# Causal self-attention of a decoder layer: three bf16 parts replaced by two fp32r parts, with another order of the work

### What is the reference?

```python
x = x + _L0_attn_ref(_layernorm(x, axis=-1), L0_attn_w_qkv, L0_attn_w_out, L0_attn_b_out)
...
qkv = jnp.einsum('btc,fc->btf', x, w_qkv)
q, k, v = jnp.split(qkv, 3, axis=-1)
...
att = jnp.einsum('bhqd,bhkd->bhqk', q, k) * D ** (-0.5)
causal = jnp.tril(jnp.ones((T, T), dtype=bool))
att = jnp.where(causal[None, None], att, jnp.float32(-jnp.inf))
att = jax.nn.softmax(att, axis=-1)
out = jnp.einsum('bhqk,bhkd->bhqd', att, v)
```

### What was edited?

- Queries and keys are split into two fp32r parts instead of three bf16 parts. A head has three part products on 48 rows (50 with the two rows of the maximum). Two heads share the columns of a tile, one on rows from 0 and one on rows from 64.
- The mask products are gone. Among the maxima DVE adds the mask while it reduces (one tensor_tensor_reduce), and for the probabilities GpSimd sets the masked ones to zero after the exponential.
- Chunks are the outer order and groups the inner one. Query tiles hold two chunks, and keys and queries are loaded by group and chunk.
- The value products of two steps are issued together, and the probabilities have four buffers instead of three. A planner writes out the order of all items; nothing is left in a loop.
- The values keep a column of ones per head from the first phase on, and are no longer copied by group.

```diff
-Q_PART = [0, 1, 2, 0, 1, 0]
-K_PART = [0, 0, 0, 1, 1, 2]
-KROWS = HD * len(Q_PART)
-MROWS = KROWS + 3
+HR = 2
+HALF = P // HR
+KROWS = 3 * HD
+MROWS = KROWS + 2
...
-        parts = ph.sb("parts", [P, SLOTS, 3, CH], BF16)
-        rem = ph.sb("rem", [P, SLOTS, CH])
+        parts = ph.sb("parts", [P, SLOTS, 2, CH], F32R)
...
-                sp.wait_ge(p3_ready, n + 1)
+                sp.wait_ge(lo_ready, n + 1)
                 for half in range(2):
                     g = 2 * (ft % KD) + half
-                    sp.dma_start(io["qk_parts"][ft // KD, g, c].rearrange("a p t -> p a t"),
-                                 parts[half * GF:(half + 1) * GF, n % SLOTS, :, :]).then_inc(stored[n % SLOTS], 16)
...
+                    for r in range(HR):
+                        first = half * GF + r * HF
+                        sp.dma_start(io["qk_parts"][ft // KD, g, c, r].rearrange("a p t -> p a t"),
+                                     parts[first:first + HF, n % SLOTS, :, :].bitcast(F32)).then_inc(stored[n % SLOTS], 16)
...
+        @block.gpsimd
+        def _(pool):
+            pool.memset(keep["v"][:, :, :], 1.0).then_inc(v_blank, 1)
...
-            def triple(n):
-                dve.wait_ge(p1_ready, n + 1)
-                dve.tensor_tensor(rem[:, n % SLOTS, :], banks[:, QB + n % 3, :], parts[:, n % SLOTS, 0, :], ALU.subtract)\
-                    .then_inc(r1_ready, 1)
-            def finish(n):
-                dve.wait_ge(p2_ready, n + 1)
-                dve.tensor_tensor(parts[:, n % SLOTS, 2, :], rem[:, n % SLOTS, :], parts[:, n % SLOTS, 1, :], ALU.subtract)\
-                    .then_inc(p3_ready, 1)
+            def remainder(n):
+                dve.wait_ge(hi_ready, n + 1)
+                dve.tensor_tensor(parts[:, n % SLOTS, 1, :], banks[:, QB + n % 3, :], parts[:, n % SLOTS, 0, :], ALU.subtract)\
+                    .then_inc(lo_ready, 1)
...
+                dve.tensor_copy(value_columns(b), values(b)).then_inc(v_out, 1)
...
-            def second(n):
-                act.wait_ge(r1_ready, n + 1)
-                act.activation(parts[:, n % SLOTS, 1, :], rem[:, n % SLOTS, :], ACT.Copy).then_inc(p2_ready, 1)
...
+def chunk_order():
+    return [(g, qc) for qc in range(NC) for g in range(NG)]
...
+    RING = 3
+    SLOTS = 4
+    SWITCH = 150
+    AFTER = 4
...
+        for ci, (g, qc) in enumerate(self.chunks):
+            for qb in range(qc * BPC, (qc + 1) * BPC):
+                for c in range(qc + 1):
+                    for h in range(HG):
+                        self.tiles.append((ci, qb, c, min(CH, (qb + 1) * P - c * CH), h))
+            self.last_tile[len(self.tiles) - 1] = ci
+            self.first_step[ci] = len(self.steps)
+            self.steps += [(ci, kb, off) for q, kb, off in causal_steps() if q == qc]
+            self.last_step[ci] = len(self.steps) - 1
...
+            choices = []
+            if score < 2 * len(self.steps):
+                k, pair = score // 2, score % 2
+                ci = self.steps[k][0]
+                if ci in rows_ready and k <= value + self.SLOTS - 1:
+                    choices.append((max(pe, pair_free[pair], rows_ready[ci]), 1, "score"))
+            if head:
+                ready = max(pe, bank_free[ring_n % self.RING])
+                if head[0] == "out":
+                    ready = max(ready, copied[head[1]])
+                choices.append((ready, 0, "ring"))
+            if value < len(self.steps) and (value + 1, 1) in exp_end:
+                ci, kb, off = self.steps[value]
+                before = copied.get(ci - 1, 0.0) if kb == 0 else 0.0
+                if not (kb == 0 and ci >= 1 and ci - 1 not in copied):
+                    choices.append((max(pe, exp_end[value + 1, 1], before), 2, "value"))
+            if not choices:
+                act = copy_out()
+                continue
+            start, _, kind = min(choices)
...
+            if kind == "score":
+                k, pair = score // 2, score % 2
+                ci, kb, off = self.steps[k]
+                self.order.append(("score", k, pair))
+                pe += 30 + (CH - off) * 0.85
+                done = value_end.get(k - self.SLOTS, 0.0)
+                act = max(act, pe + 60, done) + 200 + 1.667 * (CH - off)
+                pair_free[pair] = act + 60
+                masked = 900 if kb >= BPC * self.chunks[ci][1] else 100
+                exp_end[k, pair] = act + masked
+                score += 1
+            elif kind == "value":
+                for _ in range(2):
+                    ci, kb, off = self.steps[value]
+                    self.order.append(("value", value))
+                    pe += 20 + (CH - off) * 1.7
+                    value_end[value] = pe + 100
+                    if value == self.last_step[ci]:
+                        ocopies.append(ci)
+                    value += 1
...
-        qst, kst = ph.sb("qst", [P, NH * T], BF16), ph.sb("kst", [P, NH * T], BF16)
-        vg = ph.sb("vg", [P, NB, HG, 32])
-        prob = ph.sb("prob", [P, 3, HG, CH])
+        GT = HG // HR * T
+        GC = HG // HR * CH
+        qst, kst = ph.sb("qst", [P, 2 * NG * GC], F32R), ph.sb("kst", [P, NG * GT], F32R)
+        vh = keep["v"]
+        prob = ph.sb("prob", [P, plan.SLOTS, HG, CH])
...
-            load(0, 0, 1, first_in[0])
-            load(0, 1, NC, first_in[1])
...
+            for ci, (g, qc) in enumerate(chunks):
+                sp.wait_ge(ring_read, ring["rows", ci] + 1)
+                own = query(g, 0, qc * CH)
+                for r in range(HR):
+                    sp.dma_start(qst[r * HALF + KROWS:r * HALF + MROWS, own:own + 2 * CH].bitcast(F32)
+                                 .rearrange("a (n t) -> a n t", t=P),
+                                 nrow[r * NU:(r + 1) * NU, ci % 2, :].bitcast(F32)).then_inc(nm_in[ci % 2], 16)
+                if qc + 1 < NC:
+                    if qc >= 1:
+                        sp.wait_ge(s_ready, 2 * (plan.last_step[ci - NG] + 1))
+                    load(g, qc + 1)
...
+            for k, (ci, kb, off) in enumerate(steps):
+                if not diagonal_step(k):
+                    continue
+                for pair in range(2):
+                    pool.wait_ge(exp_done, 2 * k + pair + 1)
+                    own = prob[:, k % plan.SLOTS, 2 * pair:2 * pair + 2, off:off + P]
+                    pool.affine_select(out=own, in_=own, pattern=[[0, 2], [1, P]], compare_op=ALU.is_ge, fill=0.0,
+                                       base=0, channel_multiplier=-1).then_inc(masked, 1)
...
-            def max_tile(r, u, bank):
-                qb, c, width, h = tiles[u]
-                out = banks[:, bank, 0:width]
-                diagonal = c == qb // BPC
-                last = pe.matmul(out, qst[0:KROWS, at(query(r, h, qb * P), P)],
-                                 kst[0:KROWS, at(query(r, h, c * CH), width)], start=True, stop=not diagonal)
-                if diagonal:
-                    last = pe.matmul(out[:, width - P:width], identb[:, :], mask_qk[:, :], start=False, stop=True)
+            def max_tile(u, bank):
+                ci, qb, c, width, h = tiles[u]
+                g, qc = chunks[ci]
+                pe.wait_ge(part_in[g][qc], PARTS_IN)
+                rows = rows_of(h, KROWS)
+                return pe.matmul(banks[:, bank, 0:width], qst[rows, at(query(g, h, qb * P), P)],
+                                 kst[rows, at(key(g, h, c * CH), width)], start=True, stop=True)
...
-            def scores(g, s, pair):
-                qc, kb, off = steps[s]
+            def scores(k, pair):
+                ci, kb, off = steps[k]
+                g, qc = chunks[ci]
+                if k == 0 and pair == 0:
+                    pe.wait_ge(ones_in, HR * 16)
                 if kb == 0 and pair == 0:
-                    pe.wait_ge(nm_in[qc % 2], g * (NC // 2 * ROWS_IN) + (qc // 2 + 1) * ROWS_IN)
-                if s >= 1:
-                    pe.wait_ge(exp_done, g * (2 * NS) + 2 * (s - 1) + pair + 1)
+                    pe.wait_ge(nm_in[ci % 2], (ci // 2 + 1) * ROWS_IN)
+                if k >= 1:
+                    pe.wait_ge(exp_done, 2 * (k - 1) + pair + 1)
                 for h in (2 * pair, 2 * pair + 1):
-                    out = banks[:, S + h, off:CH]
-                    diagonal = kb >= BPC * qc
-                    last = pe.matmul(out, kst[0:MROWS, at(query(g, h, kb * P), P)],
-                                     qst[0:MROWS, at(query(g, h, qc * CH + off), CH - off)],
-                                     start=True, stop=not diagonal)
-                    if diagonal:
-                        last = pe.matmul(out[:, 0:P], identb[:, :], mask_kq[:, :], start=False, stop=True)
+                    rows = rows_of(h, MROWS)
+                    last = pe.matmul(banks[:, S + h, off:CH], kst[rows, at(key(g, h, kb * P), P)],
+                                     qst[rows, at(query(g, h, qc * CH + off), CH - off)], start=True, stop=True)
```

(222 more changed lines are left out.)

261 lines of the change are left out of this document (59 added, 202 removed).

### What did one profiled run look like?

One profiled execution on the slowest core, in us unless ns is written; L12 is line 12 of the kernel. 1 busy time (PEld: TensorE's weight loads), 2 busy tenths in 40 slices (PEclk: granted clock), 3 DMA queues, 4 the chain that ended last, 5 costly groups with the idle time before them and its releaser, 6 DMA issues. The chain is left out here.

```text
span 1267.5 us, 20579 instructions
## 1 busy us (share of the span) xinstructions
PE 1106.9 (87%) x7001; PEld 603.3 (48%) x7001; DVE 805.2 (64%) x1600; ACT 666.1 (53%) x748; POOL 240.4 (19%) x176
## 2 busy tenths in 40 slices
PE   5858999999969999997289999897558999999997
PEld 4713333333323333325279999787443344343433
DVE  7679988877857787805855666456892443444443
ACT  3504456665645566684423333222216887878784
POOL 0090000000000000004340000031902444434443
PEclk9959999999979999999689999978757999999998
DMA  4674201500430000003110000000545555545562
GB/s 129 178 98 64 38 2 28 75 1 2 64 41 1 2 2 2 1 1 123 56 43 1 0 0 0 2 9 20 136 116 122 119 119 114 121 116 130 114 136 50
DMA packets 36036, 75.27 MB, mean 59 GB/s; under 512 B 7950, under 2 KB 24462, under 8 KB 31758
## 3 DMA queue, kind: packets, MB, share of 16 engines
q1 hardware_dynamic: 35520, 74.03, 26.7%
q0 software_dynamic: 432, 0.10, 0.1%
HBM read 58.28 MB, written 9.44 MB: 53 GB/s over the span
## 5 line engine op out<-in xcount | busy, mean ns | idle before, releaser
L653 DVE TENSOR_REDUCE att_pmax<-att_banks 128x1 f32<-128x512 f32 (+3 forms) x640 | 352.2, 604 | 69.4 <-PE att_banks L531 40.5
L633 ACT ACTIVATE att_prob<-att_banks 128x1024 f32<-128x1024 f32 (+3 forms) x320 | 276.0, 895 | 225.8 <-PE att_banks L574 121.3
L1601 ACT ACTIVATE ffn_hid<-ffn_banks 128x1536 f32<-128x1536 f32 x171 | 239.6, 1449 | 55.4 <-PE ffn_banks L1554 55.4
L531 PE MATMUL att_banks<-att_kst,att_qst 96*128 (+4 forms) x640 | 214.6, 364 | 46.1 <-DMA att_kst<-scratch_qk_parts 18.9
L1615 DVE SCALAR_TENSOR_TENSOR keep_v<-ffn_banks,keep_b,keep_attn 128x512 f32<-128x512 f32 x128 | 96.1, 751 | 177.6 <-PE ffn_banks L1562 177.6
L570 PE MATMUL att_banks<-att_qst,att_kst 99*128 (+4 forms) x640 | 178.7, 352 | 2.0 <-DMA att_qst<-att_nrow 0.7
L1545 POOL TENSOR_TENSOR keep_v<-keep_v 128x512 f32<-128x512 f32 x96 | 123.3, 1284 | 214.3 <-DVE keep_v L1615 214.2
L531 PEld LDWEIGHTS att_banks<-att_kst,att_qst 96*128 96x128 bf16 (+1 forms) x640 | 61.0, 98 | 204.6 <-issue 102.2
L1554 PE MATMUL ffn_banks<-keep_stack,keep_w 98*128 98x512 f32 x512 | 154.9, 425 | 3.5 <-PEq L106 3.3
L585 PE MATMUL att_banks<-att_prob,att_vg 128*32 128x512 f32 (+3 forms) x1280 | 148.4, 540 | 4.9 <-ACT att_osb L642 4.9
L1554 PEld LDWEIGHTS ffn_banks<-keep_stack,keep_w 98*128 98x128 f32 x512 | 87.9, 192 | 113.0 <-ACT ffn_hid L1601 60.1
(11 more groups left out here) (229 smaller groups left out, 1604.8 us busy)
## 6 DMA issues: line engine op xcount, KB each, us to landing
keep_attn<-scratch_gates SPq DMA_DIRECT2D x128, 256.0 KB, 4.5
scratch_qk_parts<-qkv_parts SPq DMA_DIRECT2D x32, 192.0 KB, 3.1
att_kst<-scratch_qk_parts SPq DMA_DIRECT2D x18, 256.0 KB, 15.2
keep_stack<-route_th SPq DMA_DIRECT2D x32, 128.0 KB, 2.3
att_qst<-scratch_qk_parts SPq DMA_DIRECT2D x3, 768.0 KB, 9.5
qkv_x<-in_x SPq DMA_DIRECT2D x4, 512.0 KB, 6.6
keep_x<-in_x SPq DMA_DIRECT2D x4, 512.0 KB, 6.8
keep_stack<-route_tl SPq DMA_DIRECT2D x16, 128.0 KB, 2.4
```

Source lines behind the costliest of these rows:

```text
L531: last = pe.matmul(out, qst[0:KROWS, at(query(r, h, qb * P), P)], kst[0:KROWS, at(query(r, h, c * CH), width)], start=True, stop=not diagonal)
L633: act.activation(prob[:, s % 3, heads, off:CH], banks[:, 2 * pair:2 * pair + 2, off:CH], ACT.Exp, scale=SCALE).then_inc(exp_done, 1)
L653: return dve.tensor_reduce(pmax[:, n, c:c + 1], banks[:, bank, 0:width], AX.X, ALU.max)
L1601: act.activation(hid[:, first:first + len(own), :], banks[:, A + UB * (j % 2):A + UB * (j % 2) + len(own), :], ACT.Gelu).then_inc(gelu_don ...
```

### How fast was the old version?

| | |
|---|---|
| time, median of 3 (lowest to highest) | 1272.34 us (1271.03 to 1275.82) |
| profiled execution, its own time | 1269.32 us |
| its span | 1267.5 us |
| busy: PE, DVE, ACT, POOL | 1106.9, 805.2, 666.1, 240.4 us |
| maxima: PE L531, DVE L653 | 214.6, 352.2 us |
| scores: PE L570, exponential: ACT L633 | 178.7, 276.0 us |
| values: PE L585 | 148.4 us |

### What did the forecast say?

The prediction took TensorE to bound the attention phase, with DVE next. Its terms, 50 - 15 + 24 + 10 + 3 = 72 us, less 10 us of waits, left 62 us: 1210 us, range 1172 to 1246 us.

### What happened to the run time?

The kernel now needs 6.1% more time.

The changed kernel takes 1348.24 us (median of 4, 1343.39 to 1359.14) against 1271.83 us for the kernel before: ratio 1.0607, 95% interval 1.0576 to 1.0637. It is slower by 76 us, where 62 us less were forecast.

What follows compares the result with a forecast made beforehand.

Steps and rivals of the forecast that it cites:

- TensorE bounds the phase: From about 67 to 565 us TensorE was said to pace the kernel, busy 95.02 of 100 us in one stretch.
- The products' own streaming stays, one column a cycle in fp32r as in bf16: In the attention phase, the products' streaming time on TensorE was expected to stay the same in the new format.
- halve the rate of a product: Rival: split products with 48 or 50 rows stream at half rate, kernel near 1400 us; slower in all 0.08.
- a slower start: Milder rival: small first chunks wait for maxima and GpSimd masks, time stays at 1285 us; slower in all 0.08.
- Heads in different rows one after the other: On TensorE, products of heads placed in different rows were expected to stream in turn, without overlap.
- Masks gone, 50 us: Mask products removed from TensorE, priced at their weight loads of 0.10 us each: 50 us gained.
- 15 us for longer weight loads: Loads of 0.20 us hide behind 512 columns, not 128 or 256; some 250 narrow products lose 0.06 us each.
- Value steps in pairs, 24 us from fewer changes: Issuing two value steps together saves changes to other products on TensorE, 0.15 us at each of 160 places.
- The start, 10 us: After the projection only the first chunk must be loaded, so TensorE idles less: 10 us at most.
- DVE as the next floor: DVE carries some 385 us of work in the phase, and would be 90% busy near 430 us.
- grow by 10 us: DVE's diagonal reductions now read a mask as well, which was expected to add some 10 us of work.
- Its waits did change as expected: With DVE near its limit, 10 us of the gain was taken as turned into waits for the three banks.

### Why was the prediction wrong?

The main cause: TensorE's clock. The change makes each score and maximum product fill 48 or 50 of the array's 128 rows instead of 96 or 99, and the granted clock of the attention phase falls from 0.98 to about 0.73, that is, TensorE spends much of the phase at 1.2 instead of 2.4 GHz. With only the rows of the kernel before cut to 48, in its own order and in bf16, the clock fell to 0.58 and the time rose from 1271.9 to 1595.5 us. With the changed kernel's products spread to 64 rows per head, by rows that mostly add zeros, the clock was 0.87 and the time 1306.7 us instead of 1348.2, although the first maxima had to wait 46.3 us for a transfer. Spread over all 128 rows, with the two heads of a tile summed into one score (a kernel for measuring only) and the start put right, the clock was 0.99 and the time 1259.7 us. So the change as it stands lost 76 us, and in that last form, at full clock, it gains 11.5. The 88 us between the two are not an exact price of the clock, since products over 128 rows give up the overlap of the two row halves and that kernel also starts somewhat earlier.

The Trainium skill, "TensorE: Matmul & The Clock Gate", section "What's actually happening", says that "the default state is throttled, and activity releases the throttle", and ties the clock to how busy the engine has been. By busy time alone these traces disagree: with the rows of the kernel before cut to 48, 743.41 us busy of 750 went with a clock of 0.58, while the kernel before was busy 406.31 of 440 us at 0.98. Here the filled rows decided.

Point by point:

- TensorE bounds the phase: right. It is busy 93.59 of 100 us after, 95.02 before. That its busy share would price the change was wrong, since the same share holds fewer columns at the lower clock.
- "The products' own streaming stays, one column a cycle in fp32r as in bf16": this is the step that failed. The cycle itself got longer, and the sum had no term for the clock. The unchanged value products show it, 860 ns instead of 604. The prediction looked at rows only as something that might halve the rate of a product, over 200 us on TensorE; it gave that and a slower start together 0.08.
- Heads in different rows one after the other: wrong. Products in the two row halves overlap. Between 152.3 and 156.6 us, at 1.2 GHz, the changed kernel puts 7168 columns of scores and maxima through in 4.27 us, where 5.97 us would be needed one after the other.
- Masks gone, 50 us, less 15 us for longer weight loads: both terms were mis-sized. From the start of each product on TensorE to the start of the next, the masks held 69.5 us, waits included, of which their own columns were some 30 us (512 masks, 0.06 us each where nothing waits). But at full clock over 128 rows the maximum and score products took 358.9 us where they had taken 282.3, that is 77 us and not 15. An fp32r load of 0.19 us is not hidden even by 512 columns there: two such products stand 0.23 us apart where the load begins with the product ahead, 0.34 us where it begins 0.1 us later, and 0.22 us in bf16. Masks, maxima and scores together came to 351.8 us before and 358.9 us after. That the loads cause this is read from the traces, not shown by a run.
- Value steps in pairs, 24 us from fewer changes: half was there, and was lost again. At full clock over 128 rows the value products took 129.6 us in pairs and 141.2 us in single steps, but the maxima and scores took 12.2 us more in pairs. The times are 1259.7 and 1258.0 us. At the changing clock pairs took 1348.2 us and single steps 1326.5 us; how much of that comes through the clock is open.
- The start, 10 us: not seen as busy time (TensorE was busy 19.60 of the 40 us after the projection, against 20.75), though the first value product came at 98.9 us instead of 107.6. The orders differ and the clock of this stretch was 0.51 against 0.62, so what the start was worth stays open. The first maxima still wait for their loads and the first scores for the ones, 13.0 us.
- DVE as the next floor: its work did not grow by 10 us but fell from 387.9 to 366.2 us. Its waits did change as expected, but removing 36 us of them at full clock moved the end by 2 us.
- In sum, at full clock over 128 rows the change is worth 11.5 us, not 62. What it would be worth at full clock with the two halves overlapping was not measured.

### What carries over to other kernels?

When a change makes matmuls fill fewer rows at the same number of columns, read the granted clock of the stretch after it, and take an unchanged group of products as a thermometer: here they went from 604 to 860 ns. Rows that only add zero are not waste if they bring the clock back: going from 48 or 50 to 64 rows took the kernel from 1348.2 to 1306.7 us. Filling them is a cheap trial. And price a product by what stands between its start and the next one's, its columns or its weight load, before taking its neighbour away: in fp32r the load, 0.19 us, set the distance even at 512 columns, and took back all that the masks had cost.

### What did the runs show of the hardware that was not expected?

- The granted clock against the rows that the score and maximum products fill: 96 or 99 rows 0.98; 48 rows in bf16 0.58; 48 or 50 rows in fp32r, in two row halves, 0.72; 64 rows, also in halves, 0.87; 128 rows 0.99. Why 48 rows in bf16 stood lower than in fp32r is open. So is the part that the values play: whether 64 rows in each half would come to full clock with other values in them, or 128 rows would keep it with zeros in place of the other head, was not tried.
- Products in the two row halves overlap. In this timeline of the changed kernel, TensorE between 152.3 and 156 us at 1.2 GHz:

```profile
152.34 0.79 PE L633 MATMUL att_banks<-att_qst,att_kst 50*128 50x512 f32 x2
152.93 0.87 PE L609 MATMUL att_banks<-att_kst,att_qst 48*128 48x512 f32 x2
153.36 0.87 PE L633 MATMUL att_banks<-att_qst,att_kst 50*128 50x512 f32 x2
...
154.34 1.11 PE L633 MATMUL att_banks<-att_qst,att_kst 50*128 50x512 f32 x2
...
155.42 1.10 PE L633 MATMUL att_banks<-att_qst,att_kst 50*128 50x512 f32 x2
```

  two score products of 512 columns, 0.85 us of streaming (1024 / 1.2 GHz), return every 1.0 to 1.1 us and leave room for two maximum products each time. The Trainium skill, "TensorEngine Tiling (Array Packing)", "Key Properties", says that tiles run loads and products in parallel; this trace agrees. It softened the low clock: the maximum products took 179.6 us of TensorE's time in the changed kernel at 0.73, from start to start, and 199.0 us over 128 rows at 0.99.
- A reduction with a mask on DVE (tensor_tensor_reduce) is two records, 686 ns for 512 columns and a further 83 ns that reads the accumulator and overlaps the next.
